# Clamping the second attention on GpSimd, paired score products in the third, later key groups and a new order ahead of the first

## The chip, the cores and the metric

The kernel runs on all 8 NeuronCores of one Trainium2 chip. Each core has a matrix engine (TensorE, PE), a vector engine (VectorE, DVE), an activation engine (ScalarE, ACT), a general engine (GpSimd, POOL) and a sync engine (SyncE, SP) that here only issues DMAs. Each engine runs its own instruction list in order, and lists meet only at semaphores. PE writes into PSUM (8 banks of 512 floats per partition); GpSimd works on SBUF alone. All cores run the same program on their own part of the batch, and nothing passes between them. The metric is the device time of the slowest core, in microseconds. Before the change it was 650.95 us, the median of three runs (649.58 to 669.78).

## The reference

`x` is 32 batches of 128 tokens by 128 dims, `ctx` 32 batches of 77 tokens by 128 dims. Four gated layers follow each other:

```python
x = x + tanh(g_xattn[0]) * L0_xattn(layernorm(x), ctx)   # 16 heads of 8 dims, q, k and v with biases
x = x + tanh(g_ffn[0])   * L0_ffn(layernorm(x))          # 8 experts, each takes its best tokens of all 32 batches
x = x + tanh(g_xattn[1]) * L1_xattn(layernorm(x), ctx)   # 16 heads of 64 dims, both sides normalised again
x = x + tanh(g_ffn[1])   * L1_ffn(layernorm(x))          # butterfly matrices around a gelu
x = x + tanh(g_xattn[2]) * L2_xattn(layernorm(x), ctx)   # self-attention, score maps convolved 3x3 per head
...                                                      # two more expert layers, and a fourth attention
```

In `L2_xattn` the 16 score maps (128x128 per head) of a batch are masked, convolved with a 3x3 kernel that belongs to batch and head, masked again, and go through a softmax. Since the first expert layer chooses tokens over all 32 batches, every core computes `L0_xattn` for all 32 batches and the other layers for its own 4.

## The kernel before, in words

Each engine's program is written by hand; `Stage.wait(engine, name, i, k)` waits until event `name` has been counted so often. There is no planner: the order of the calls in the source is the order of each engine's list.

**First attention** (the first 200 us). Queries and keys are split into three bf16 parts, since the scores are computed as exact products of parts. `front_stats`, `front_rstd`, `front_norm`, `tokens`, `queries`, `split_queries` (DVE, POOL, DVE, PE and ACT, PE and ACT, POOL) make the queries of a *pair* of batches; `queries_in` (SP) copies the parts with 6 DMAs into a ring of 4 slots. The keys of 6 batches are a *group*: `keys(g)` makes them on PE and ACT, `rest_of_keys(e, g)` splits them (group 0 on DVE, the others on POOL) into `kparts`, of which there is one, and `keys_in(g, h)` copies each half with 6 DMAs into `krep`, which has 2 slots. So `rest_of_keys(g)` waits, in `keys_taken`, until the DMAs of group g-1 have landed, and `keys_in(g)` until group g-2 has been used. After the start, all engines run `slot(b, s, u)` for batch b = 0 to 36: in slot b PE computes the scores of batch b, the products for the row maxima of batch b+2 (`maxima_scores`), and the output of batches b-1 and b-2. `KEYS_AT[b]` and `VALUES_AT[b]` say in which slot a group of keys or values is made; both use one PSUM bank, taken in the order `SPARE`. Group g is first needed by `maxima_scores(6g)`, in slot 6g-2. In each slot POOL's first work is `values_of(b)`, for which PE waits in the next slot (`attend(b)`).

Ahead of the slots stands a part written out call by call, different on every engine: the first pairs' queries, the first two key groups, the maxima of batches 0 and 1, and (on DVE) the six small products that fold the gates into the biases `gb`. The statistics of pairs share one set of buffers: `front_stats(s)` waits for `front_norm(s-1)`.

**Second attention** (about 310 to 368 us): 4 batches of 4 chunks of 4 heads. Per chunk PE makes scores, ACT the exponential into `PT1`, DVE clamps it in place (`clip`, 77x512, min and max in one instruction), PE multiplies by the values and by ones, and DVE takes the reciprocal of the sums and multiplies (`normed1`, per half batch). Its `scores` already alternate between a product on rows 0 to 63 of the array and one on rows 64 to 127, into two banks. Meanwhile POOL builds the matrices (`taps`) by which the third attention convolves, with `kernel_bands(i, u)`: five instructions per batch. For the first two batches they are built here, for the others during the third attention.

**Third attention** (about 384 to 490 us): 4 batches s, each in 6 chunks t of 3 blocks of rows; even chunks hold heads 0 to 7 (dims 0 to 63), odd ones heads 8 to 15 (dims 64 to 127). PE's list per chunk: `scores(t)` (3 products of 64 rows by 128 columns), parts of other steps, `convolve(t-1)` (3 products, 384 wide), `turn_maps(t-3)` (3 transposes). Each product is two MATMUL records, since f32 takes two. DVE's list: `keep(t)` (masks the scores out of bank t%2), then `less_max(t-1)` (three instructions). `scores(t)` waits only for `keep(t-2)`, the last user of its bank.

## Time and profile before

| | us |
|---|---|
| median of 3 runs (649.58 to 669.78) | 650.95 |
| the profiled execution, its own time | 652.12 |
| its span on the slowest core (core 1) | 650.3 |
| spans of the 8 cores | 633.1 to 650.3 |
| granted TensorE clock, mean of core 1 | 0.908 |
| first attention on core 1 | to about 197 |
| second attention | about 310 to 368 |
| third attention | about 384 to 490 |

All durations below come from the one profiled execution, whose time is 1.17 us above the median and 1.8 us above its span. A row of a timeline shows start, length, engine, line, operation, output and input, the number of instructions merged into it, and in brackets how long the engine had been idle and what released it. In the profile L1233 and L1237 are the helpers through which all products and all transposes go, so those are told apart by shape.

### The profile page before, as it was taken

What the parts mean: (1) busy time and instruction counts of PE and PEld (TensorE: products, weight loads), DVE (VectorE), ACT (ScalarE), POOL (GpSimd) and SP (SyncE); (2) the same over time, 40 slices, a digit from 0 to 9 for tenths busy, and PEclk for the clock granted to TensorE, in tenths of its full rate; (3) what the DMA queues carried; (4) which work ended last, traced back from release to release, by engine and by line L of the source; (5) the groups of instructions that cost most, each with busy time, mean ns of one, the idle gap of its engine ahead of it and who ended that gap; (6) DMA issues with size and microseconds to landing.
All of it is one profiled execution on the core that took longest, in us unless ns stands there. A gap on an engine that the chain in (4) does not pass through costs nothing.

```text
span 650.3 us, 12667 instructions; the slowest of 8 cores (633.1 to 650.3 us)
## 1 busy us (share of the span) xinstructions
PE 561.8 (86%) x4567; PEld 438.4 (67%) x4567; DVE 404.0 (62%) x1198; ACT 281.0 (43%) x666; POOL 190.4 (29%) x303
## 2 busy tenths in 40 slices
PE   3599969999984878799778679999999998789998
PEld 1377757777763667684566556767677876579897
DVE  5589748999855854458788726654636474774311
ACT  2277737778760543546411222322223214455443
POOL 4555264746320200003900221633010243240000
PEclk9689969999995986999979589998978899799999
DMA  5734433242201342370000250000000000000000
GB/s 147 198 101 110 121 86 103 78 116 79 54 3 37 119 154 68 93 251 2 1 0 2 82 177 1 2 0 2 0 1 2 9 1 2 0 2 1 1 10 8
DMA packets 40263, 36.10 MB, mean 56 GB/s; under 512 B 7773, under 2 KB 33829, under 8 KB 40074
## 3 DMA queue, kind: packets, MB, share of 16 engines
q1 hardware_dynamic: 39770, 34.94, 19.2%
q8 instruction: 37, 0.61, 0.4%
q10 hardware_dynamic: 432, 0.36, 0.2%
q14 instruction: 24, 0.20, 0.1%
HBM read 24.79 MB, written 0.26 MB: 39 GB/s over the span
## 4 chain that ended last, share of the span: by engine, by line
PE 67%; DVE 15%; ACT 5%; issue 4%; DMA 4%; POOL 3%; SPq 1%; DVEq 0%; ACTq 0%; POOLq 0%
PE ps L1233 61%; PE ps L1237 5%; DVE arena L2474 3%; DMA arena<-bfly_dn_dram 2%; ACT arena L833 2%; DMA arena<-bfly_up_dram 1%; DVE x L2436 1%; ACT arena L862 1%; DVE arena L2383 1%; SPq L461 1%; DVE arena L2469 1%; DVE arena L440 1%; DMA arena<-arena 1%; DVE smx L2152 1%; DVE arena L2275 1%
## 5 line engine op out<-in xcount | busy, mean ns | idle before, releaser
L1233 PE MATMUL ps<-arena 128*77 128x128 bf16 (+11 forms) x3500 | 406.4, 299 | 38.2 <-DVE arena L2477 9.9
L1233 PEld LDWEIGHTS ps<-arena 128*128 128x128 f32 (+7 forms) x3500 | 311.8, 152 | 109.2 <-issue 41.7
L833 ACT ACTIVATE arena<-ps 128x128 f32<-128x128 f32 (+6 forms) x195 | 65.4, 364 | 61.6 <-PE ps L1233 30.0
L911 ACT ACTIVATE arena<-ps 77x512 f32<-77x512 f32 x128 | 75.1, 592 | 35.9 <-PE ps L1233 34.5
L1237 PE MATMUL ps<-eye,arena 128*128 128x128 f32 (+3 forms) x294 | 56.4, 294 | 16.9 <-DVE arena L440 9.5
L1237 PEld LDWEIGHTS ps<-eye,arena 128*128 128x128 f32 (+3 forms) x294 | 34.9, 146 | 38.0 <-issue 29.0
L2152 DVE TENSOR_REDUCE smx<-ps 128x6 f32<-128x462 f32 (+1 forms) x96 | 52.0, 571 | 0.7
L2535 DVE TENSOR_TENSOR arena<-ps,arena 128x384 f32<-128x384 f32 x24 | 13.4, 558 | 41.4 <-PE ps L1233 41.4
L1214 ACT ACTIVATE arena<-ps,b 128x256 f32<-128x256 f32 x64 | 26.9, 471 | 25.4 <-PE ps L1233 25.0
L446 POOL TENSOR_TENSOR veps<-mv,eps 128x2 f32<-128x2 f32 (+1 forms) x12 | 2.3, 194 | 120.1 <-DVE mv L434 120.1
L1115 ACT ACTIVATE arena<-ps 128x336 f32<-128x336 f32 (+1 forms) x40 | 12.3, 352 | 48.5 <-PE ps L1237 48.5
L2064 DVE SCALAR_TENSOR_TENSOR x<-ps,comb,x 128x128 f32<-128x128 f32 x32 | 9.7, 346 | 35.6 <-PE ps L1233 35.6
L2474 DVE RECIPROCAL arena<-ps 128x512 f32<-128x512 f32 x8 | 26.8, 3344 | 0.0
L1125 ACT ACTIVATE arena<-arena 128x384 f32<-128x384 f32 x24 | 12.6, 525 | 32.2 <-DVE arena L2539 32.2
L1233 PE MATMUL ps<-w0x,arena 128*77 128x128 f32 (+1 forms) x128 | 24.7, 306 | 1.7 <-ACT arena L833 0.4
L1233 PE MATMUL ps<-hTall,arena 128*128 128x256 f32 x96 | 25.3, 397 | 0.9 <-ACT hTall L1056 0.9
L440 DVE TENSOR_SCALAR arena<-x,f_mv,f_rs 128x128 f32<-128x128 f32 x32 | 12.0, 416 | 22.2 <-POOL f_rs L448 22.2
L1233 PE MATMUL ps<-arena,w0x 128*128 128x256 f32 (+2 forms) x44 | 20.3, 554 | 6.1 <-DMA b<-b_dram 5.2
L2861 POOL TENSOR_TENSOR arena<-band,kern 128x768 f32<-128x768 f32 x12 | 18.2, 1514 | 22.1 <-PE ps L1233 21.4
L1233 PEld LDWEIGHTS ps<-w0x,arena 128*77 128x77 f32 (+1 forms) x128 | 17.3, 176 | 9.0 <-ACT arena L833 7.4
L1028 ACT ACTIVATE arena<-ps 128x258 f32<-128x258 f32 (+1 forms) x24 | 10.9, 456 | 25.2 <-PE ps L1233 24.9
L1066 ACT ACTIVATE arena<-ps 77x512 f32<-77x512 f32 x16 | 8.6, 588 | 29.1 <-PE ps L1233 29.1
(279 smaller groups left out, 765.2 us busy)
## 6 DMA issues: line engine op xcount, KB each, us to landing
arena<-arena SPq DMA_DIRECT2D x96, 64.0 KB, 2.0
arena<-arena SPq DMA_DIRECT2D x54, 57.8 KB
arena<-w_dram SPq DMA_DIRECT2D x8, 256.0 KB, 3.1
arena<-w_dram SPq DMA_DIRECT2D x1, 2048.0 KB, 8.6
arena<-bfly_up_dram SPq DMA_DIRECT2D x7, 256.0 KB, 3.2
arena<-bfly_dn_dram SPq DMA_DIRECT2D x7, 256.0 KB, 2.7
x<-x_dram SPq DMA_DIRECT2D x3, 512.0 KB, 5.3
arena<-wkv_dram SPq DMA_DIRECT2D x1, 1024.0 KB, 8.6
```

What stands on the lines that cost most here:

```text
L440: e.tensor_scalar(dst(u), src(u), mvs[0:rows, u, 0:1], rs[0:rows, u:u + 1], ALU.subtract, ALU.mult)\
L833: e.activation(out_, in_, ACT.Copy).then_inc(s[name], 1)
L911: e.activation(PT0[0:NT, b % 2, 4 * k:4 * k + 4, :].rearrange("p h q -> p (h q)"), ps[0:NT, st_bank(b, k), :], ACT.Exp, scale=HD ** -0.5). ...
L1115: a = e.activation(dst, src, ACT.Copy)
L1125: e.activation(m, m, ACT.Exp, scale=HD ** -0.5).then_inc(l2x["p"], 1)
L1214: a = e.activation(h1_3[:, n % 2, c, :], ps[:, 2 * (n % 2) + b, (c % 2) * 2 * P:(c % 2 + 1) * 2 * P], ACT.Relu, bias=b1_3[:, n, c:c + 1])
L1233: return e.matmul(o_, lhsT, rhs, start=start, stop=stop)
L1237: return e.transpose(o_, in_, eye[0:n, 0:n])
L2152: e.tensor_reduce(smx0[:, b % 2, 2 * p0:2 * p1], ps[:, k, 0:(p1 - p0) * 2 * NT].rearrange("p (h t) -> p h t", t=NT), AX.X, ALU.max)\
L2474: e.reciprocal(over_den[:, k, :], ps[:, 6 + k, :]).then_inc(l1x["rden"], 1)
L2535: e.tensor_tensor(m, chunk(2 + c % 2), negm[:, block:block + CH, :], ALU.add).then_inc(s["biased"], 1)
L2861: t(e.tensor_tensor(tap3[:, r].rearrange("p (g j) t -> p g j t", g=NG), over(over(band[:, r, :], 1, 3), 1, NG), over(kernels[:, bt(i, u), ...
```

## The change

Four edits, independent of each other.

1. **Order ahead of the first attention.** DVE: `front_stats(1)` goes ahead of `rest_of_keys(0)`; `front_stats(3)` and the bias products go ahead of the maxima of batch 0; `front_norm(3)` goes behind the maxima of batch 1; `shift_spread(0)` behind `values(0)`. POOL: `front_rstd` of pairs 1, 2 and 3 each one or two steps earlier; `rest_of_keys(1)` behind `split_queries(2)`. PE: `tokens(2)` and `values(0)` ahead of `maxima_scores(0)`. ACT: the tanh of the gates earlier, `shift_turned(0)` behind `queries(2)`. SP: the loads of `gb` and of the shift rows ahead of `keys_in(0, 0)`.
2. **Later key groups.** Groups 3, 4 and 5 are made in slots 10, 16 and 22 instead of 8, 14 and 20; `SPARE` follows.
3. **Clamps.** All 16 `clip` move from DVE to POOL. `kernel_bands(0, 1)` moves from before them to the end of the layer, ahead of POOL's first step of the third attention.
4. **Paired scores.** `scores` of the third attention now makes two chunks (t, t+1) in one go, its products alternating between rows 0 to 63 (into bank 0) and 64 to 127 (bank 1). It stands at the end of iterations 1, 3 and 5 for the next two chunks, and waits for `keep` of both chunks before.

```diff
-SPARE = (("k", 0), ("k", 1), ("v", 0), ("v", 1), ("k", 2), ("v", 2), ("k", 3), ("v", 3), ("v", 4), ("k", 4), ("v", 5), ("k", 5), ("v", 6), ("v", 7))
-KEYS_AT = {6 * g - 10: g for g in range(2, KGROUPS)}
+SPARE = (("k", 0), ("k", 1), ("v", 0), ("v", 1), ("k", 2), ("v", 2), ("v", 3), ("k", 3), ("v", 4), ("k", 4), ("v", 5), ("v", 6), ("k", 5), ("v", 7))
+KEYS_AT = {2: 2, **{6 * g - 8: g for g in range(3, KGROUPS)}}
...
@@ sync
             load("ctx", *LOADS["ctx"])
+            load("gb", *LOADS["gb"])
+            shift_rows(0)
             keys_in(0, 0)
             queries_in(0)
-            shift_rows(0)
-            load("gb", *LOADS["gb"])
...
@@ vector, ahead of the slots
             front_norm(0)
+            front_stats(1)
             rest_of_keys(e, 0)
-            front_stats(1)
             front_norm(1)
             front_stats(2)
             front_norm(2)
-            for part in range(len(A_BANKS)):
-                maxima(0, part)
-            shift_parts(0)
-            shift_spread(0)
-            e.wait_ge(s_w["l0x"], 16 * len(LOADS["l0x"]))
-            values(0)
             front_stats(3)
-            front_norm(3)
-            for part in range(len(A_BANKS)):
-                maxima(1, part)
-            shift_parts(1)
...
+            for part in range(len(A_BANKS)):
+                maxima(0, part)
+            shift_parts(0)
+            e.wait_ge(s_w["l0x"], 16 * len(LOADS["l0x"]))
+            values(0)
+            shift_spread(0)
+            for part in range(len(A_BANKS)):
+                maxima(1, part)
+            shift_parts(1)
+            front_norm(3)
...
@@ tensor, third attention
-            def scores(i, u, c):
+            def scores(i, u, first):
                 s = l2x
-                if c == 0:
+                if first == 0:
                     s.wait(e, "qM", i, u + 1)
                     s.wait(e, "kT", i, u + 1)
-                s.wait(e, "keep", i, NCH * u + c + 1 - 2)
-                group, block = place(c)
-                dims = slice(group * HG * HD, (group + 1) * HG * HD)
+                s.wait(e, "keep", i, NCH * u + first)
                 for n in range(CH):
-                    m = mm(quarter(c % 2, n), qM[dims, u, block + n].rearrange("p h r -> p (h r)"), kT2[dims, u, :])
-                m.then_inc(s["s_ps"], 1)
+                    for c in range(first, first + NG):
+                        group, block = place(c)
+                        dims = slice(group * HG * HD, (group + 1) * HG * HD)
+                        m = mm(quarter(c % 2, n), qM[dims, u, block + n].rearrange("p h r -> p (h r)"), kT2[dims, u, :])
+                        if n == CH - 1:
+                            m.then_inc(s["s_ps"], 1)
...
+            scores(0, 0, 0)
             for s in range(OWN):
                 for t in range(NCH):
-                    scores(*of(s), t)
...
                     for at in lagged(s, t, PT_LAG):
                         turn_maps(*at)
+                    if t % NG == 1 and t + 1 < NCH:
+                        scores(*of(s), t + 1)
+                    elif t % NG == 1 and not last:
+                        scores(*of(s + 1), 0)
...
@@ gpsimd, ahead of the slots
             front_rstd(0)
+            front_rstd(1)
             split_queries(0)
-            front_rstd(1)
+            front_rstd(2)
+            front_rstd(3)
             split_queries(1)
-            front_rstd(2)
+            split_queries(2)
             rest_of_keys(e, 1)
-            split_queries(2)
-            front_rstd(3)
...
@@ gpsimd, second attention
-            for u in range(2):
-                kernel_bands(0, u)
+            kernel_bands(0, 0)
+            for b in range(OWN):
+                for c in range(4):
+                    clip(b, c)
...
             for edge in (0, KP - 1):
                 e.memset(A0[:, :, :, edge], 0.0).then_inc(s_pad, 1)
+            kernel_bands(0, 1)
             l1f.wait(e, "xup", 0, 1)
```

POOL's list from the start to the first `values_of` (L446 and L448 are `front_rstd`, the 128x256 ones `split_queries`, the 128x462 ones `rest_of_keys(1)`). Before:

```order
L446 TENSOR_TENSOR f_ve<-f_mv,eps 128x2
L448 TENSOR_TENSOR f_rs<-f_ve,nhalf 128x2
L478 CAST arena<-arena 128x462
L480 TENSOR_TENSOR arena<-arena 128x462
L482 CAST arena<-arena 128x462
L484 TENSOR_TENSOR arena<-arena 128x462
L2763 TENSOR_TENSOR arena<-arena 128x256
L2765 CAST arena<-arena 128x256
L2767 TENSOR_TENSOR arena<-arena 128x256
L446 TENSOR_TENSOR f_ve<-f_mv,eps 128x2
L448 TENSOR_TENSOR f_rs<-f_ve,nhalf 128x2
L2774 COPY arena<-arena 77x8x8 x2
```

These begin with pair 2's `front_rstd`; pair 3's comes last. The change has them so:

```order
L446 TENSOR_TENSOR f_ve<-f_mv,eps 128x2
L448 TENSOR_TENSOR f_rs<-f_ve,nhalf 128x2
L2761 TENSOR_TENSOR arena<-arena 128x256
L2763 CAST arena<-arena 128x256
L2765 TENSOR_TENSOR arena<-arena 128x256
L2761 TENSOR_TENSOR arena<-arena 128x256
L2763 CAST arena<-arena 128x256
L2765 TENSOR_TENSOR arena<-arena 128x256
L478 CAST arena<-arena 128x462
L480 TENSOR_TENSOR arena<-arena 128x462
L482 CAST arena<-arena 128x462
L484 TENSOR_TENSOR arena<-arena 128x462
```

Here the first two rows are pair 3's, and only then come the splits of pairs 1 and 2 and the keys' split.

POOL's list from the end of the expert layer to the third attention, where L2855 is the clamp, L2864 to L2867 are `kernel_bands`, L2884 the two edge columns, and the last row makes the masked queries of batch 0 (before, `kernel_bands` stood twice in a row ahead of the first L446, with no clamp). The change:

```order
L2864 TENSOR_TENSOR arena<-band,kern 128x768 x3
L2866 TENSOR_TENSOR arena<-arena 128x768
L2867 TENSOR_TENSOR arena<-arena 128x768
L2855 TENSOR_SCALAR arena<-arena 77x512 x16
...
L2884 MEMSET arena 128x36 x2
L2864 TENSOR_TENSOR arena<-band,kern 128x768 x3
L2866 TENSOR_TENSOR arena<-arena 128x768
L2867 TENSOR_TENSOR arena<-arena 128x768
L446 TENSOR_TENSOR veps<-mv,eps 128x2
L448 TENSOR_TENSOR rstd<-veps,nhalf 128x2
L493 TENSOR_TENSOR x<-x,gb 128x256
L2894 TENSOR_TENSOR arena<-arena,hmask 128x1152
```

The second set of matrices now stands between the edge columns and the first layer norm of the third attention.

PE's list in the third attention, two iterations of the first batch (128x128 from arena are scores, 128x384 the convolution, L1237 the transposes). Before:

```order
L1233 MATMUL ps<-arena 128x128 x3
L1233 MATMUL ps<-arena 128x384 x3
L1237 MATMUL ps<-eye,arena 128x128 x3
L1233 MATMUL ps<-arena 128x128 x3
L1233 MATMUL ps<-arena 128x384 x3
```

The change:

```order
L1233 MATMUL ps<-arena 128x384 x3
L1237 MATMUL ps<-eye,arena 128x128 x3
L1233 MATMUL ps<-arena 128x384 x3
L1237 MATMUL ps<-eye,arena 128x128 x3
L1233 MATMUL ps<-arena 128x128 x6
```

Three score products ahead of every convolution have become six ahead of every second one.

## Rows read from the trace of the kernel before

**Rows 1.** The page: the span, and the chain that ended last
```profile
span 650.3 us, 12667 instructions; the slowest of 8 cores (633.1 to 650.3 us)
...
PE 67%; DVE 15%; ACT 5%; issue 4%; DMA 4%; POOL 3%; SPq 1%; DVEq 0%; ACTq 0%; POOLq 0%
```

**Rows 2.** Stretches: from:to, length, busy by engine, granted clock, DMA share, GB/s
```profile
22.60:36.30 13.70, 8.59 (x52) 6.44 (x52) 9.49 (x30) 5.36 (x13) 5.25 (x11) 0.50 0.58 171
84.00:94.30 10.30, 7.73 (x67) 5.93 (x67) 5.28 (x19) 3.17 (x8) 8.40 (x18) 0.50 0.37 94
387.00:484.00 97.00, 95.19 (x450) 65.92 (x450) 52.80 (x110) 24.42 (x69) 26.31 (x18) 0.91 0.00 1
```

**Rows 3.** Timeline of DVE at the start: `front_norm` of pairs 2 and 3
```profile
20.38 1.64 DVE L440 TENSOR_SCALAR arena<-x,f_mv,f_rs 128x128 f32<-128x128 f32 x2 [5.25 <-POOL f_rs L448]
...
29.25 0.61 DVE L440 TENSOR_SCALAR arena<-x,f_mv,f_rs 128x128 f32<-128x128 f32 x2 [2.87 <-POOL f_rs L448]
```

**Rows 4.** Timeline of POOL at the start: the last `front_rstd`
```profile
28.45 0.70 POOL L448 TENSOR_TENSOR f_rs<-f_ve,nhalf 128x2 f32<-128x2 f32 x1
```

**Rows 5.** Timeline of PE: `maxima_scores(2)` and the transpose behind it in slot 0
```profile
30.55 1.28 PE L1233 MATMUL ps<-arena 96*128 96x154 bf16 x8 [3.66 <-DVE smx L2152]
31.88 0.29 PE L1233 MATMUL ps<-eye,arena 128*32 128x128 bf16 x1
```

**Rows 6.** PE in slot 10: `maxima_scores(12)`, then `attend`
```profile
83.97 1.15 PE L1233 MATMUL ps<-arena 96*128 96x154 bf16 x8 [3.44 <-issue]
...
87.92 2.67 PE L1233 MATMUL ps<-arena 77*32 77x128 f32 x36 [2.57 <-POOL arena L2774]
```

**Rows 7.** POOL there: `rest_of_keys(3)` begins, then `values_of(9)`
```profile
84.03 0.57 POOL L478 CAST arena<-arena 128x462 bf16<-128x462 f32 x1 [11.69 <-DMA arena<-arena]
...
87.45 0.41 POOL L2774 COPY arena<-arena 77x64 f32<-77x64 f32 x2
```

**Rows 8.** SP there: the second half of key group 2
```profile
78.25 3.93 SPq L461 DMA_DIRECT2D arena<-arena  x6
```

**Rows 9.** DVE in the second attention: clamps, first reciprocal, a later pair of clamps
```profile
317.55 5.89 DVE L2469 TENSOR_SCALAR arena<-arena 77x512 f32<-77x512 f32 x4 [1.88 <-ACT arena L1066]
323.37 3.34 DVE L2474 RECIPROCAL arena<-ps 128x512 f32<-128x512 f32 x1
...
350.77 0.75 DVE L2469 TENSOR_SCALAR arena<-arena 77x512 f32<-77x512 f32 x2
```

**Rows 10.** The stretch of `kernel_bands(0, 1)`, columns as in rows 2
```profile
316.50:325.20 8.70, 6.21 (x80) 4.08 (x76) 7.65 (x5) 3.24 (x7) 8.29 (x5) 1.00 0.01 2
```

**Rows 11.** POOL's groups by shape, near a clamp in size: busy, mean ns
```profile
L2830 POOL TENSOR_TENSOR arena<-arena 77x512 f32<-77x512 f32 x2 | 2.5, 1269 | 8.0 <-DVE arena L2296 8.0
...
L482 POOL CAST arena<-arena 128x462 bf16<-128x462 f32 x4 | 2.4, 588 | 0.3
```

**Rows 12.** Timeline of POOL ahead of the third attention
```profile
372.44 0.23 POOL L2879 MEMSET arena<- 128x36 f32 x2
377.24 0.19 POOL L446 TENSOR_TENSOR veps<-mv,eps 128x2 f32<-128x2 f32 x1 [4.56 <-DVE mv L434]
```

**Rows 13.** PE: paired scores of the second attention; a chunk of the third, and what follows
```profile
321.82 1.10 PE L1233 MATMUL ps<-arena 64*77 64x128 f32 x16
...
414.77 0.93 PE L1233 MATMUL ps<-arena 64*128 64x128 f32 x6
415.63 1.06 PE L1233 MATMUL ps<-vaug,arena 128*128 128x9 f32 x8
```

**Rows 14.** Third attention: PE's convolution and `less_max` by shape, then DVE's timeline of one turn
```profile
L1233 PE MATMUL ps<-arena 128*128 128x384 f32 x132 | 53.7, 548 | 0.6 <-DVE arena L2528 0.6
L2535 DVE TENSOR_TENSOR arena<-ps,arena 128x384 f32<-128x384 f32 x22 | 12.3, 558 | 39.1 <-PE ps L1233 39.1
...
419.21 0.56 DVE L2535 TENSOR_TENSOR arena<-ps,arena 128x384 f32<-128x384 f32 x1 [1.70 <-PE ps L1233]
420.87 0.55 DVE L2528 TENSOR_TENSOR arena<-ps,arena 128x384 f32<-128x384 f32 x1
```

More of the change, by code:

```diff
@@ L88 @@
 VSLOTS = 3
-SPARE = (("k", 0), ("k", 1), ("v", 0), ("v", 1), ("k", 2), ("v", 2), ("k", 3), ("v", 3), ("v", 4), ("k", 4), ("v", 5), ("k", 5), ("v", 6), ("v", 7))
-KEYS_AT = {6 * g - 10: g for g in range(2, KGROUPS)}
+SPARE = (("k", 0), ("k", 1), ("v", 0), ("v", 1), ("k", 2), ("v", 2), ("v", 3), ("k", 3), ("v", 4), ("k", 4), ("v", 5), ("v", 6), ("k", 5), ("v", 7))
+KEYS_AT = {2: 2, **{6 * g - 8: g for g in range(3, KGROUPS)}}
 VALUES_AT = {4 * v - 3: v for v in range(1, NB // VGROUP)}
-assert [b for b, _ in sorted([(6 * g - 10, g) for g in range(2, KGROUPS)] + [(4 * v - 3, v) for v in range(1, NB // VGROUP)])] == sorted([*KEYS_AT, *VALUES_AT])
+assert [("k", KEYS_AT[b]) if b in KEYS_AT else ("v", VALUES_AT[b]) for b in sorted([*KEYS_AT, *VALUES_AT])] == list(SPARE[3:])
 VROWS = 32
@@ L938, in _ @@
             half_keys_in(e, 0, 1)
+            e.wait_ge(s_w["l0x"], 16 * len(LOADS["l0x"]))
+            e.activation(tg[:, :], tg[:, :], ACT.Tanh).then_inc(s_tanh, 1)
             tokens(1)
             queries(1)
-            e.wait_ge(s_w["l0x"], 16 * len(LOADS["l0x"]))
-            e.activation(tg[:, :], tg[:, :], ACT.Tanh).then_inc(s_tanh, 1)
             keys(1)
             tokens(2)
+            queries(2)
             shift_turned(0)
-            queries(2)
             def slot(b, s, u):
@@ L1425, in _ @@
             keys(1)
-            maxima_scores(0)
+            tokens(2)
             e.wait_ge(s_w["l0x"], 16 * len(LOADS["l0x"]))
             values(0)
-            tokens(2)
+            maxima_scores(0)
+            queries(2)
             shift_turn(0)
-            queries(2)
             maxima_scores(1)
@@ L2198, in _ @@
             front_norm(2)
-            for part in range(len(A_BANKS)):
-                maxima(0, part)
-            shift_parts(0)
-            shift_spread(0)
-            e.wait_ge(s_w["l0x"], 16 * len(LOADS["l0x"]))
-            values(0)
             front_stats(3)
-            front_norm(3)
-            for part in range(len(A_BANKS)):
-                maxima(1, part)
-            shift_parts(1)
             e.wait_ge(s_tanh, 1)
@@ L2215, in _ @@
                 biases(e.tensor_scalar(gb[:, j, :], gb[:, j, :], tg[:, gate:gate + 1], None, ALU.mult))
+            for part in range(len(A_BANKS)):
+                maxima(0, part)
+            shift_parts(0)
+            e.wait_ge(s_w["l0x"], 16 * len(LOADS["l0x"]))
+            values(0)
[4 more added lines that the diff above has]
+            front_norm(3)
             def slot(b, s, u):
@@ L2464, in queries @@
                 e.tensor_copy(qT1[:, c, steps2(i), :], pair(c)).then_inc(l1n["q_dve"], 1)
-            def clip(b, c):
-                probs = PT1[0:NT, b % 2, 4 * c:4 * c + 4, :].rearrange("p h t -> p (h t)")
-                l1x.wait(e, "ex", b, c + 1)
-                e.tensor_scalar(probs, probs, math.exp(LIMIT), math.exp(-LIMIT), ALU.min, ALU.max).then_inc(l1x["p"], 1)
             def normed1(b, k):
@@ L2487, in _ @@
             for b in range(OWN):
-                clip(b, 0)
-                clip(b, 1)
                 if b:
                     normed1(b - 1, 1)
-                clip(b, 2)
-                clip(b, 3)
                 if b:
@@ L2852, in _, with clip @@
             e.tensor_tensor(x[:, 0:OWN, :], x[:, 0:OWN, :], over(gb[:, 1, :], 1, OWN), ALU.add).then_inc(l1n["xb"], 1)
+            def clip(b, c):
+                probs = PT1[0:NT, b % 2, 4 * c:4 * c + 4, :].rearrange("p h t -> p (h t)")
+                l1x.wait(e, "ex", b, c + 1)
+                e.tensor_scalar(probs, probs, math.exp(LIMIT), math.exp(-LIMIT), ALU.min, ALU.max).then_inc(l1x["p"], 1)
             def kernel_bands(i, u):
```

## The prediction

> **What bounds the kernel now.** I read the page's chain first: two thirds of the time that ended last is PE's, 15% DVE's, 4% DMA and 3% POOL [rows 1]. An edit is therefore worth what it takes from PE's own list or from a wait of PE. Next come three stretches, to see in which state PE is where the edits act. In the third attention PE is busy for 95.19 of 97.00 us at a granted clock of 0.91; at the start and in slots 10 and 11 the clock is 0.50, which is 1.2 GHz, and PE has idle time [rows 2]. The waits tell who holds it there. At the start DVE's `front_norm` of pairs 2 and 3 waits 5.25 and 2.87 us for POOL's f_rs [rows 3]; POOL's last f_rs is done only at 29.15 [rows 4], because the keys' split and a queries' split stood ahead of it. PE idles 3.66 us for the maxima behind `front_norm(3)` [rows 5]. In slot 10 it idles twice: 3.44 us for a landing and 2.57 us for `values_of(9)` [rows 6]. In the third attention it idles next to nothing: 0.6 us for `keep` in all, while DVE idles 39.1 us ahead of `less_max` [rows 14].
>
> The sum stands against the profiled execution, 652.12 us, 1.2 above the median; its span is 650.3.
>
> **Edit 1, the start.** DVE's list reached the maxima of batch 1 only after `front_norm(3)`: 2.87 us of wait and 0.61 of work [rows 3]. Both leave that place, since f_rs of pair 3 no longer stands behind the splits and `front_norm(3)` is behind the maxima: 3.5 us, and PE's idle of 3.66 [rows 5] says the same. That is the lower end if only this wait goes. The 5.25 us of pair 2 [rows 3] go too, and with them the maxima of batch 0 come earlier. But DVE now does `front_stats(3)` and the bias products first, and the landing of the first queries does not move much, so less than 5.25 can be had. Walking the new lists with the old durations I get the maxima of batch 1 done at about 25.1 and the transpose of slot 0 at about 25.6 instead of 31.88 [rows 5]: 6.2 us. What moves later: `rest_of_keys(1)` on POOL, to about 24.6 to 28.1, with two `values_of` behind it until about 30, just when slot 1 needs them. SP passes two small loads ahead of the first keys; its later copies have some 3 us in hand. I take -6.0, ends -2 (SP's queue or POOL decides) and -6.5.
>
> **Edit 2, the key groups.** In slot 8 POOL could not start `rest_of_keys(3)` for 11.69 us, since the copies of group 2 were under way; it began at 84.03 and `values_of(9)` came behind it, at 87.45 [rows 7]. With group 3 in slot 10 nothing stands ahead of `values_of(9)`, and the 2.57 us [rows 6] go. The 3.44 us ahead of it stay: `maxima_scores(12)` waits for the second half of group 2, issued by SP from 78.25 to 82.18 [rows 8], and nothing of that is moved. After the two idles the clock was 0.50 for 10.30 us with 7.73 of them PE's [rows 2]. If the second idle goes, part of it may be granted again; I count 0.7, with ends 0 and 2.5 (a third of 7.73). Groups 4 and 5 move likewise; no wait stands there to be taken. Sum -3.3, ends -1.5 (new waits of `maxima_scores` for the later keys) and -5.
>
> **Edit 3, the clamps.** On DVE the first four stretch over 5.89 us and hold the first reciprocal until 323.37; a later pair takes 0.75 [rows 9]. A GpSimd clamp has no row. It reads one tensor, as the cast of 128x462, 588 ns; the two-input form at its own shape takes 1269 ns [rows 11]. I take 0.6, nearest in kind, and keep 1.27 as the end. The first reciprocal then comes about 2.3 us earlier (1.2 by the dear clamp), batches 1 and 2 wait on PE's chain either way, and the last batch gains about the 0.7 us of its last clamps: -3.0. Against it stands `kernel_bands(0, 1)`. Its 8.29 us of POOL [rows 10] lay beside other engines' work. Now they start behind the edge columns, at 372.44 + 0.23 = 372.7, and end at 381.0, where POOL's first layer norm step of the third attention began at 377.24 [rows 12]. So the norm, the queries and PE's first scores come 3.7 us later; both times shift alike with what came before. I take +3.6. Net +0.6, ends -1.0 and +2.5.
>
> A rule against this edit: by the Trainium skill, "GPSIMD Engine Reference", section 4.1, elementwise work belongs on VectorE, since GpSimd is about twice as slow on two inputs, and about at line rate on one; section 8 adds that the two engines share their SBUF interfaces. By the first half this edit is the wrong way round, by the second the cheap clamp is right; the dear and the cheap clamp of the rows bound the same question.
>
> **Edit 4, the pairs.** A chunk's six score records start at 414.77 and the next work at 415.63, so a chunk costs 0.86; the last of them has the length of a lone one, and (0.93 - 0.28)/5 = 0.13 is the spacing [rows 13] (0.28 is about what is left for one record). In the second attention 16 alternating records take 1.10, so a pair comes every (1.10 - 0.28)/7 = 0.117 us [rows 13]: two products in the time of one. Two chunks are 6 such pairs: 5 x 0.117 + 0.28 = 0.87 long, 0.80 to the next start, against 1.72. That saves 0.92 for each of 12 pairs, 11.0 us, where PE has no idle time to lose it in [rows 2]. Those rows of the second attention load 77 columns of weights, these 128. If the loads and not the streams set the 0.117, a load of 128 columns costs 0.117/2 x 128/77 = 0.097, two chunks 12 x 0.097 + 0.08 = 1.25, and the saving is 0.47 x 12 = 5.6: that is the poor end.
>
> The new wait: the pair stands behind `keep` of both chunks before it. `keep(t)` stands on DVE behind `less_max(t-2)`, which starts when the convolution ends and runs, `keep` included, from 419.21 to 421.42, 2.21 us [rows 14]. PE meanwhile has a convolution, 53.7 us for 22 chunks or 2.4 each [rows 14], and two sets of transposes. So `keep` is in time by some tenths, and late where DVE has a step of another layer between. I allow 0.5 in all: -10.5, ends -5 and -12.
>
> **Sum.** 652.1 - 6.0 - 3.3 + 0.6 - 10.5 = 632.9. Forecast: 633.
>
> **Rivals.**
> - *The wait of the pairs stalls PE (slower).* If DVE comes to `keep` a whole turn late, PE waits the 2.21 us [rows 14] at each of 12 pairs: 26.5 more, 659. It decides from (652.1 - 632.9)/12 = 1.6 us a pair. For it: both banks must be free at once, so a chunk of slack is gone. Against it: 39.1 us of idle DVE [rows 14]. 4%.
> - *The loads are serial.* Edit 4 gives 5.6: 638. For it: six loads fill most of each chunk. Against it: the pairs of rows 13 run at twice the rate of single products. 18%. By the Trainium skill, "TensorEngine Tiling (Array Packing)", Key Properties, different tiles can load and multiply in parallel, while a change of tiling mode drains the array; by the first the rich end holds.
> - *The start's gain doesn't come*, since SP's queue or POOL's `values_of` binds in slots 0 and 1: -2 instead of -6, 637. For it: POOL's last split ends within a microsecond of its need. 13%.
> - *The clock takes it back.* Core 1 is the slowest of cores that span 633.1 to 650.3 [rows 1], at a mean clock of 0.91 in the third attention [rows 2]. Denser pairs change what is granted; one more stretch like slot 10's, 10.30 us at half clock, costs about half of the 7.73 busy, 3.9, and two cost 7.7: 637 to 641. 15%. It could also give as much: 7%, about 627.
>
> **Numbers.** My forecast has 43%. 633 is the likeliest sum; from 623 (the clock and most of the rich ends) to 646 (two rivals at once) some 8 in 10 lie. Faster by over 2% means under 637.9; what a measurement can tell from no change lies between that and 664. The forecast and the good clock count as faster (50%), with the start's rival (13%), half of the serial loads and a third of the clock's: 0.77. Some 0.06 of that falls beyond the bound by the terms' own spread: 0.71. Slower by over 2% needs the stalled pairs and a second miss: 0.03. Within 2% is the rest, 0.26, the stalled pairs by themselves among it.
>
> **What would show it.** The transpose of slot 0 at about 25.6. In slot 10 the 3.4 us wait alone, without the one for `values_of`. The first reciprocal about 2.3 us sooner behind the first scores; a clamp of about 0.6 on POOL. `rstd` of the third attention directly behind `kernel_bands`, and PE's first scores later behind the expert layer by about 3.6. A row of 12 score records of about 0.87 us, no PE idle on `keep`, and a third attention some 10 us shorter. The forecast is wrong if that row lasts 1.3, if PE waits at the pairs, or if the late matrices cost more than their 3.6 because the edge columns themselves come later.

## The result and the profile after

In three rounds beside the kernel before, the change took 0.9756 of its time (95% interval 0.9721 to 0.9791), faster by over 2%. Beside the later experiments it was measured again: 0.9759 (0.9717 to 0.9802). The undisturbed executions were 633.4, 633.8 and 638.3 us; the median of all six is 647.94, since in three of them one die (four of the eight cores) ran at a lower clock; such executions are left out of every ratio here, and the profiles of `no_pairs` (die 1 over 1% longer; two of its five long cores below are on the other die) and `loads_back` are of that kind. The forecast was 633 with a range of 623 to 646. The total was right, and by luck: two of its four terms were too large, one had the wrong sign, and the granted clock gave about what they lacked.

The page of the changed kernel; its first row answers [rows 1]:

```profile
span 631.6 us, 12667 instructions; the slowest of 8 cores (621.0 to 631.6 us)
PE 546.3 (86%) x4567; PEld 427.8 (68%) x4567; DVE 397.0 (63%) x1182; ACT 280.8 (44%) x666; POOL 201.2 (32%) x319
...
PE 67%; DVE 14%; ACT 6%; issue 5%; DMA 3%; SPq 3%; POOL 3%; DVEq 0%; POOLq 0%; ACTq 0%
```

PE and the chain look as before; SP's queue has gone from 1% to 3% of the chain. Most of the time is found by comparing stages, core by core. Each number of this table is the median over the 8 cores of one profiled execution, worked out from the starts of PE's records ("conv" is from the first convolution of the third attention to the end of the last):

| us | before | change | change again |
|---|---|---|---|
| transpose of slot 0 at | 31.9 | 29.9 | 30.4 |
| transpose of slot 4 at | 51.0 | 50.1 | 50.3 |
| slot 8 to slot 14 | 36.9 | 35.5 | 34.3 |
| slot 14 to slot 20 | 30.1 | 29.8 | 29.8 |
| transpose of slot 30 at | 182.5 | 179.5 | 177.9 |
| second attention's first scores to the first convolution | 69.3 | 68.4 | 68.1 |
| conv | 95.6 | 89.3 | 89.3 |
| conv, the longest of the 8 cores | 102.3 | 89.5 | 89.4 |
| end, median core | 638.3 | 626.4 | 627.8 |
| end, slowest core | 650.3 | 631.6 | 632.7 |

The median core gained 11.9 us, the slowest 18.7. The conv rows say most of why they differ: before, two of the eight cores took 102 us for conv, with the change none over 90. Those two ended last, at 650.3 and 649.8; the next, core 7, took 95.6 for conv and ended at 645.0. So 5.3 of the 18.7 us are the two long conv stretches. What else sets a core apart lies between slot 30 and the second attention, 126.5 to 134.6 us on the cores of one execution.

**The start.** PE on core 3 (core 1, the core of [rows 5], has the same steps 0.3 to 0.7 us earlier, the wait at 2.56):

```profile
19.20 1.86 PE L1233 MATMUL ps<-w0x,arena 128*77 128x128 f32 x8 [0.40 <-ACT arena L888]
23.51 0.71 PE L1233 MATMUL ps<-arena 96*128 96x154 bf16 x8 [2.46 <-DMA arena<-arena]
...
30.01 0.29 PE L1233 MATMUL ps<-eye,arena 128*32 128x128 bf16 x1 [0.82 <-DVE arena L2173]
```

The 3.66 us of [rows 5] are gone, and 2.46 us of another kind have come, for the landing of the first queries. SP's queue on core 3 up to 19 us (start, length of the issues; L461 are the keys' copies, L752 the queries'):

```profile
6.85 2.76 SPq L717 DMA_DIRECT2D gb<-obias_dram  x2
9.66 1.09 SPq L733 DMA_DIRECT2D arena<-c_shift_dram  x1
10.87 4.58 SPq L461 DMA_DIRECT2D arena<-arena  x6
15.49 3.75 SPq L752 DMA_DIRECT2D arena<-arena  x6
```

The same queue, same core, in the kernel before:

```profile
9.18 4.08 SPq L461 DMA_DIRECT2D arena<-arena  x6
13.31 3.75 SPq L752 DMA_DIRECT2D arena<-arena  x6
```

Core 3 is one of the later cores. On the median core the keys' copies start 0.4 us later (9.2 to 9.6) and the last of the queries' six 1.5 later (16.6 to 18.1), but that one lands 4.8 later, at 23.3 instead of 18.5: from issue to landing it takes 5.0 us where it took 2.0. All six on core 3, before, then with the change:

```profile
DMA to landing us min/median/max: 2.0/2.4/2.6
DMA to landing us min/median/max: 2.8/4.2/4.8
```

The loads that now stand ahead are not small beside a copy of 64 KB (KB each, then us to landing):

```profile
arena<-c_shift_dram SPq DMA_DIRECT2D x1, 462.0 KB, 8.3
gb<-obias_dram SPq DMA_DIRECT2D x1, 320.0 KB, 6.7
```

With 64 KB more for the second part of `gb` they are 846 KB; at the 194 GB/s that core 1 moved from 8 to 24 us that is 4.5 us, an estimate from these rows, and near the 4.8. That their bytes are the reason is argued from this, not shown apart from the issues. In the eight executions with the loads ahead that copy took 5.0 us or more on the median core, in the six with them behind 2.0.

**The clamps and the matrices.** POOL on core 3:

```profile
314.98 1.30 POOL L2855 TENSOR_SCALAR arena<-arena 77x512 f32<-77x512 f32 x2 [1.24 <-ACT arena L1066]
...
364.29 4.57 POOL L2864 TENSOR_TENSOR arena<-band,kern 128x768 f32<-128x768 f32 x3
368.95 1.81 POOL L2866 TENSOR_TENSOR arena<-arena 128x768 f32<-128x768 f32 x1
370.84 1.80 POOL L2867 TENSOR_TENSOR arena<-arena 128x768 f32<-128x768 f32 x1
372.71 0.19 POOL L446 TENSOR_TENSOR veps<-mv,eps 128x2 f32<-128x2 f32 x1
```

A clamp takes 0.65 us (two in 1.30). The matrices run for 8.35 us and the norm's step comes directly behind them; DVE shows the wait:

```profile
373.80 0.60 DVE L440 TENSOR_SCALAR hn<-x,mv,rstd 128x128 f32<-128x128 f32 x2 [5.16 <-POOL rstd L448]
```

In the stretch of the first clamps the first reciprocal starts at 318.39, 5.26 us behind the first score product at 313.13. Before it was 323.37 - 315.82 = 7.55: 2.3 less, as forecast. What PE made of it is seen on cores at full clock throughout, core 4 before and core 1 with the change: the time between the first scores of the second batch and of the third, then to those of the fourth (columns as in [rows 2]). Before:

```profile
315.35:326.76 11.41, 8.21 (x90) 5.82 (x88) 10.87 (x9) 2.15 (x4) 3.23 (x2) 1.00 0.01 1
326.76:337.01 10.25, 8.15 (x89) 5.82 (x89) 9.59 (x9) 2.15 (x4) 0.00 (x0) 1.00 0.01 2
```

The change:

```profile
317.15:326.50 9.35, 8.08 (x92) 5.82 (x90) 8.01 (x4) 2.15 (x4) 2.62 (x5) 1.00 0.01 2
326.50:336.10 9.60, 8.08 (x91) 5.82 (x90) 8.26 (x5) 2.15 (x4) 2.44 (x4) 1.00 0.01 3
```

DVE was busy for 10.87 of 11.41 us. The second batch gained 2.06, the third 0.65, the first 0.85 and the fourth nothing: 3.6 in all, 34.1 to 30.5.

**The pairs.** PE on core 3, columns as in [rows 13]:

```profile
403.31 0.94 PE L1233 MATMUL ps<-arena 64*128 64x128 f32 x12
404.17 0.33 PE L1237 MATMUL ps<-eye,hn 128*128 128x128 f32 x1
404.34 2.10 PE L1233 MATMUL ps<-arena 128*128 128x384 f32 x6
406.28 0.49 PE L1237 MATMUL ps<-eye,arena 128*128 128x128 f32 x3
407.39 1.06 PE L1233 MATMUL ps<-vaug,arena 128*128 128x9 f32 x8 [0.63 <-ACT arena L1115]
```

Two chunks' scores are now 0.94 us for 12 records, and the next work starts 0.86 behind them. Where chunk by chunk each took 0.86 [rows 13], that is 0.86 saved for each of 12 pairs, 10.3 us; one pair lies ahead of the first convolution, so 9.5 of it are in conv. The last row is the first sign of what happened to the rest. PE's waits on core 3 from 382 to 466, total, times, longest:

```profile
PE ps L1233 <- ACT arena L1115: 1.9, 3, 0.6
PE ps L1233 <- ACT oT L833: 1.2, 2, 0.6
PE ps L1237 <- DVE x L2546: 0.9, 1, 0.9
PE ps L1233 <- DVE x L2546: 0.9, 1, 0.9
PE ps L1233 <- DVE arena L2526: 0.8, 1, 0.8
PE ps L1237 <- DVE hn L440: 0.2, 1, 0.2
```

On the same core of the kernel before, from 381 to 478, two were there:

```profile
PE ps L1233 <- DVE x L2548: 0.9, 1, 0.9
PE ps L1237 <- DVE x L2548: 0.9, 1, 0.9
```

The 0.8 is for `keep`, but it is not a wait of the pairs: it is the first convolution's own, and stood there before too. The change, then the kernel before, core 3:

```profile
381.78 1.62 PE L1233 MATMUL ps<-arena 128*128 128x384 f32 x2 [0.84 <-DVE arena L2526]
379.53 2.26 PE L1233 MATMUL ps<-arena 128*128 128x384 f32 x3 [0.60 <-DVE arena L2528]
```

New inside conv are 1.9 + 1.2 + 0.2 = 3.3 us, the same on all eight cores (1.8 of idle became 5.1). 9.5 - 3.3 = 6.2 is most of what conv lost on core 3, 95.6 to 88.75, and what it lost by the medians, 95.6 to 89.3; the remaining 0.7 on core 3 was not taken apart.

### The profile page after: what moved, and what is told of

The parts are those of the page before. It is cut to its first block, busy times and chain, and to the rows that moved or that the text cites. A ratio compares the mean times of both kernels' runs of the same rounds, so it can differ in the third digit from the quotient of the medians.

```text
span 631.6 us, 12667 instructions; the slowest of 8 cores (621.0 to 631.6 us)
## 1 busy us (share of the span) xinstructions
PE 546.3 (86%) x4567; PEld 427.8 (68%) x4567; DVE 397.0 (63%) x1182; ACT 280.8 (44%) x666; POOL 201.2 (32%) x319
## 4 chain that ended last, share of the span: by engine, by line
PE 67%; DVE 14%; ACT 6%; issue 5%; DMA 3%; SPq 3%; POOL 3%; DVEq 0%; POOLq 0%; ACTq 0%
PE ps L1233 62%; PE ps L1237 5%; DVE arena L2476 3%; ACT arena L833 2%; DMA arena<-bfly_dn_dram 1%; DMA arena<-bfly_up_dram 1%; SPq L717 1%; DVE x L2443 1%; ACT arena L862 1%; DVE arena L2390 1%; DMA arena<-arena 1%; DVE arena L2282 1%; DVE arena L440 1%; POOL arena L2864 1%; SPq L461 1%
## 5 line engine op out<-in xcount | busy, mean ns | idle before, releaser
L1233 PE MATMUL ps<-arena 128*77 128x128 bf16 (+11 forms) x3500 | 389.7, 297 | 29.2 <-DVE arena L2479 8.5
L1233 PEld LDWEIGHTS ps<-arena 128*128 128x128 f32 (+7 forms) x3500 | 301.6, 152 | 93.5 <-issue 29.1
L911 ACT ACTIVATE arena<-ps 77x512 f32<-77x512 f32 x128 | 75.1, 591 | 36.2 <-PE ps L1233 34.8
L1237 PE MATMUL ps<-eye,arena 128*128 128x128 f32 (+3 forms) x294 | 55.8, 291 | 12.0 <-DVE arena L440 4.1
L1237 PEld LDWEIGHTS ps<-eye,arena 128*128 128x128 f32 (+3 forms) x294 | 34.6, 145 | 33.5 <-issue 22.6
L446 POOL TENSOR_TENSOR veps<-mv,eps 128x2 f32<-128x2 f32 (+1 forms) x12 | 2.3, 194 | 81.9 <-DVE mv L434 81.8
L1233 PE MATMUL ps<-hTall,arena 128*128 128x256 f32 x96 | 26.6, 412 | 0.9 <-ACT hTall L1056 0.9
L1115 ACT ACTIVATE arena<-ps 128x336 f32<-128x336 f32 (+1 forms) x40 | 12.3, 353 | 33.3 <-PE ps L1237 33.0
L2864 POOL TENSOR_TENSOR arena<-band,kern 128x768 f32<-128x768 f32 x12 | 18.1, 1504 | 17.4 <-PE ps L1233 16.8
L1028 ACT ACTIVATE arena<-ps 128x258 f32<-128x258 f32 (+1 forms) x24 | 10.9, 456 | 26.0 <-PE ps L1233 25.6
L836 ACT ACTIVATE arena<-ps,b 128x256 f32<-128x256 f32 (+3 forms) x37 | 15.4, 461 | 13.1 <-PE ps L1233 13.1
L1155 ACT ACTIVATE arena<-ps 128x512 f32<-128x512 f32 (+1 forms) x16 | 8.7, 542 | 27.4 <-PE ps L1233 27.4
## 6 DMA issues: line engine op xcount, KB each, us to landing
arena<-w_dram SPq DMA_DIRECT2D x1, 2048.0 KB, 10.5
```

The lines of the kernel that those rows point to most:

```text
L836: e.activation(out_, in_, ACT.Identity, bias=bias).then_inc(s[name], 1)
L911: e.activation(PT0[0:NT, b % 2, 4 * k:4 * k + 4, :].rearrange("p h q -> p (h q)"), ps[0:NT, st_bank(b, k), :], ACT.Exp, scale=HD ** -0.5). ...
L1115: a = e.activation(dst, src, ACT.Copy)
L1233: return e.matmul(o_, lhsT, rhs, start=start, stop=stop)
L1237: return e.transpose(o_, in_, eye[0:n, 0:n])
L2864: t(e.tensor_tensor(tap3[:, r].rearrange("p (g j) t -> p g j t", g=NG), over(over(band[:, r, :], 1, 3), 1, NG), over(kernels[:, bt(i, u), ...
```

## The experiments

All ratios are to the kernel before, measured beside it.

**1. The pairs alone, and all but the pairs.** `pairs_only` is the kernel before with edit 4; `no_pairs` the changed one with the old `scores`:

```diff
+                    scores(*of(s), t)
...
-                    if t % NG == 1 and t + 1 < NCH:
-                        scores(*of(s), t + 1)
-                    elif t % NG == 1 and not last:
-                        scores(*of(s + 1), 0)
```

> The kernel before with the fourth edit alone. Theory A: the pairs take 10.3 us off PE's list (12 pairs of chunks, 1.72 to 0.86 us each), but PE then waits some 4.5 us in new places (the copies of the turned maps on ACT 1.9, the turned output on ACT 1.2, the mask step 0.8, small ones 0.6), so from the first convolution to the last the median core goes from 95.6 to 89.3 us, and the kernel's ratio is about 0.985 to 0.99. Rival B: the shorter third attention of the changed kernel came from its other edits or from the granted clock: then that stretch stays above 93 us here, and the ratio is above 0.993. Rival C: pairs by themselves save their full 10.3: 85.3 us, ratio 0.984 or lower.

> The changed kernel with its scores of the third attention unpaired again. Theory A: the stretch between the first and the last convolution is back at 95.6 us on the median core, all else as in the changed kernel, ratio to the kernel before about 0.985 to 0.99. Rival B (the gain there is not the pairs'): it stays at 89 to 91 us, ratio 0.976.

Measured: 0.991 (0.9867 to 0.9953) and 0.9953 (0.9912 to 0.9994). conv is 88.7 us on the median core with the pairs alone, with the same new waits; theory A holds for the stretch, B and C fall. Without the pairs nothing is left at 89; but it did not simply go back to 95.6. Three cores took 95.5, five 101. The two lengths differ by the granted clock. Two cores of `no_pairs`, one of the first kind and one of the second, from 400 to 425 us (length, PE, PEld, DVE, ACT, POOL busy, clock, DMA, GB/s), core 1 first, then core 0:

```profile
400.00:425.00 25.00, 25.00 (x135) 17.88 (x134) 14.70 (x27) 6.89 (x20) 11.25 (x8) 1.00 0.00 1
```

```profile
400.00:425.00 25.00, 25.00 (x127) 17.76 (x128) 14.33 (x27) 6.84 (x20) 9.71 (x6) 0.93 0.00 1
```

Core 0's timeline shows the same work in two speeds:

```profile
405.55 2.10 PE L1233 MATMUL ps<-arena 128*128 128x384 f32 x6
...
408.76 1.95 PE L1233 MATMUL ps<-vaug,arena 128*128 128x9 f32 x16
410.57 0.47 PE L1233 MATMUL ps<-w2x,hT 128*128 128x128 f32 x2
410.88 3.80 PE L1233 MATMUL ps<-arena 128*128 128x384 f32 x6
```

A convolution of 2.10 us takes 3.80 behind a run of 16 narrow products, PE never idle in between. Unpaired traces have it on 7 of 16 cores (2 before, 5 here), two or three times a core, each time in or right behind such a run of 16. The same run stands on the other nine cores, and in the paired kernel, without a fall; so the run alone does not decide it, and what does is open. With the pairs and the old places of `attend`, 80 core traces of ten profiled executions (two of the change, and of the other experiments all but `attend_later` and `all_three`) have conv at or below 89.7 us. So the pairs are worth 6.3 to 6.9 us on a core without these stretches and 12 to 13 on one with them; before, the slowest core was one of these, in `no_pairs` it was not (core 5, conv 95.5).

The two totals do not add up to the change: 0.9% and 0.5% against 2.4%. The edits do not depend on each other in the source, but at the total they are not independent. In its profile `pairs_only` came to slot 30 1.1 us later than the kernel before and took 1.4 us longer from the second attention's first scores to the first convolution, where edit 4 changes nothing (granted clock 0.81 against 0.85 in that stretch), and `no_pairs` had five long cores where the kernel before had two. That the clock is the whole of the gap is not shown.

**2. The matrices spread between the clamps.** One of the five instructions behind every second clamp (a clamp covers a chunk of four heads):

```diff
-            kernel_bands(0, 0)
+            kernel_bands(0, 0)
+            later = band_steps(0, 1)
             for b in range(OWN):
                 for c in range(4):
                     clip(b, c)
+                    if c % 2:
+                        next(later, None)
...
-            kernel_bands(0, 1)
```

> The changed kernel with the second set of matrices spread, one instruction (1.5 to 1.8 us) behind each second pair of clamps, instead of all five ahead of the third attention's layer norm. Theory A: they delay the norm by their place: from the last score product of the second attention to the first of the third the median core goes from 33.5 back to about 30 us, 3 us off the total, and the second attention itself stays at 32.1 us. Rival B: POOL's clamps are late by each instruction put between them, and the second attention grows by what the gap shrinks; the total stays. Rival C: the gap is set by PE or DVE and stays at 33.5.

> The kernel with the second set of matrices spread, once more beside the changed kernel. Theory A: 3 us below it, ratio lower by 0.0045. Rival B: its ratio of 0.9671 was that low by the cores' clocks of that call; it comes out equal.

Measured: 0.9671 (0.9586 to 0.9756) and, beside the change, 0.9714 (0.9675 to 0.9754) against 0.9759. From the last scores of the second attention to the first of the third 30.5 us both times instead of 33.5, the second attention itself no longer. Rival B falls: POOL's gaps are long enough. The 3.0 us of the stages are shown; at the total the two intervals overlap.

**3. The clamps back on DVE**, with both sets of matrices ahead of the second attention, as before.

```diff
-            kernel_bands(0, 0)
-            for b in range(OWN):
-                for c in range(4):
-                    clip(b, c)
+            for u in range(2):
+                kernel_bands(0, u)
...
-            kernel_bands(0, 1)
```

> The changed kernel with the clamps on DVE again and both sets of matrices at their old place. Theory A: from the first score product of the second attention to the first of the third the median core takes 66.6 us as in the kernel before, 1 more than the changed kernel's 65.6, and 4 more than the 62.7 with the matrices spread: the clamps on GpSimd are worth 4.0, the late matrices cost 3.0. Rival B: the clamps are worth the 3.0 of the forecast: 65.7. Rival C: nothing, 62.7.

Measured: 0.9801 (0.9758 to 0.9844). From the second attention's first scores to the third's, by the medians: 67.3 us; with the change 65.9, with the matrices spread 62.6 and 61.8 (here the medians of the second attention and of the gap behind it, added, since on some cores the first score records are missing). That would make the clamps worth 4.7 to 5.5 us and the late matrices 3.3 to 4.1, but the medians mix clocks: with the clamps on DVE every core had a stretch below full clock in the first three batches. On the cores at full clock from the first scores of the second attention to its last, the same stretch is 64.6 us before (cores 4 and 6), 64.0 with the change and 60.9 to 61.2 with the matrices spread. So the clamps on GpSimd are worth 3.4 to 3.7 us, the late matrices cost 2.8 to 3.1, and Theory A's 4.0 and 3.0 are near.

**4. SP's two loads back** behind the first keys and queries, DVE's bias products behind `front_norm(3)`:

```diff
-            load("gb", *LOADS["gb"])
-            shift_rows(0)
             keys_in(0, 0)
             queries_in(0)
+            shift_rows(0)
+            load("gb", *LOADS["gb"])
```

> The changed kernel with SP's loads of gb and the shift rows again behind the copies of the first keys and queries, and DVE's bias products behind the norm of pair 3. Theory A: those two loads made the first keys' copies start at 10.9 instead of 8.4 us and the first queries' at 15.5 instead of 12.7, which took from the new start most of its gain: the transpose of slot 0 comes at about 27.2 instead of 29.9 us on the median core, and the total falls by 1 to 3 us. Rival B: later steps (the queries' copies of pairs 1 to 3, POOL's splits) bind, and slot 2's transpose stays at 40 to 41 us whatever slot 0 does; total unchanged.

Measured: 0.9765 (0.9671 to 0.9858), too wide to tell. Slot 0's transpose at 27.9, slot 4's at 49.3, slot 30's at 177.9 us (change: 29.9, 50.1, 179.5; again: 30.4, 50.3, 177.9). The loads cost 2 us at slot 0 and 1 at slot 4; the rest is not resolved by this run alone. PE no longer waits for the first queries, and slot 0 is still 2.3 us behind the forecast 25.6.

**5. The old start, and the start with the loads back, beside the change.** `old_start` undoes edit 1 on all engines; `spread_loads` has the edits of 2 and 4 together.

> The changed kernel with its first edit undone: all five engines have the old order ahead of the first attention. Theory A: slot 0's transpose is back at 31.9 instead of 29.9 us on the median core, but by slot 4's it stands only 0.9 us behind the changed kernel (51.0 against 50.1), because the half clock lasts longer after the new start: the edit is worth about 1 us, ratio 0.977 to 0.98. Rival B: the 6.0 us of the forecast are there, then the ratio is 0.984 or more. Rival C: less than nothing, ratio below 0.975.

> The changed kernel with the second set of matrices spread between the clamps and SP's two loads and the bias products back at their old place; the products by the values stay as in the change. Theory A: 3.0 and about 1.6 us add up, the median core near 620 to 621, ratio some 0.007 below the changed kernel's of the same call. Rival B: the loads' part is lost in the clock of slots 0 to 10, then it equals the kernel with the matrices spread alone.

> The changed kernel itself, as the measure for the three others on the same chip: ratio 0.972 to 0.979. The stretch between the first and the last convolution of the third attention stays at 88.7 to 89.6 us on all eight cores (no stretch of half clock behind its first 20 us), if the unpaired one's two lengths (95.5 and 101) are the clock's.

Measured side by side in five rounds: old start 0.9757 (0.9717 to 0.9797), change 0.9759 (0.9717 to 0.9802), spread and loads 0.9663 (0.9626 to 0.97). The new start is worth nothing that can be measured; theory A's 1 us is not excluded. What it gains in slot 0 is 0.9 us by slot 4, and by slot 10 SP's queue decides. The second half of key group 2 is issued on core 0 in `old_start`, in the change, and in `spread_loads`:

```profile
74.68 3.93 SPq L461 DMA_DIRECT2D arena<-arena  x6
```

```profile
75.33 3.93 SPq L461 DMA_DIRECT2D arena<-arena  x6
```

```profile
73.15 3.93 SPq L461 DMA_DIRECT2D arena<-arena  x6
```

`maxima_scores(12)` waits for these copies. From core to core they start up to 5 us apart; the medians are 75.2, 75.7 (75.4 for the change again) and 73.4, and 75.0 in `loads_back`. The new start issues them no sooner. In `spread_loads` SP's row of copies is forward, and there the transpose of slot 30 came at 176.0 us, against 177.9 for the change and 178.2 for the old start beside it; that the loads' place does this is likely, not shown, as `loads_back` itself is only 0.4 ahead of the change again.

**6. The old slots of the key groups.**

```diff
-KEYS_AT = {2: 2, **{6 * g - 8: g for g in range(3, KGROUPS)}}
+KEYS_AT = {6 * g - 10: g for g in range(2, KGROUPS)}
```

> The changed kernel with the key groups again in slots 8, 14 and 20. Theory A: what the later groups gave is the wait for POOL's values in slot 10 and some slower clock behind it: between the transposes of slots 8 and 14 the median core goes from 35.5 back to about 36.7 us, and PE again idles some 2 us for values_of(9); between slots 14 and 20 from 29.8 back to 30.1. Rival B: with the new start the wait does not come back, and the stretch stays at 35.5. Rival C: the edit was worth the 3.3 us of the forecast on every core: 38.8.

Measured: 0.9763 (0.9721 to 0.9805). Slots 8 to 14 take 36.9, 14 to 20 30.7, and slot 30 comes at 182.75, 3.25 behind the change. Theory A. The other traces agree: slot 30 comes at 176.0 to 179.9 in the eleven executions with the later groups, at 182.5 to 183.6 in the three without. PE's waits from 60 to 130 on the slowest core have the one for `values_of` again:

```profile
PE ps L1233 <- issue: 4.3, 2, 3.6
PE ps L1233 <- POOL arena L2772: 2.5, 1, 2.5
```

The changed kernel has of these only the first kind:

```profile
PE ps L1233 <- issue: 2.7, 1, 2.7
```

The total does not show 3 us, against 0.9756 and 0.9759; intervals of 0.004 on either side are 2.7 us each, and which core is slowest is decided further on.

**7. The products by the values one chunk later**, to let ACT's copy come in time.

```diff
-        ATTEND = {3: (0,), 4: (1, 2), 5: (3,)}
+        ATTEND = {4: (0, 1), 5: (2, 3)}
```

> The changed kernel with the four quarters of each batch's products by the values in chunks 4 and 5 (two each), not 3, 4 and 5. Theory A: the pairs took the cover from PE's wait for ACT's copy of the last turned maps (0.63 us three times); one chunk later the copy is there, so that wait goes and the stretch between the first and the last convolution falls from 89.3 to about 87.4 us. Rival B: the wait is the sign of a balance (ACT or DVE is the bound there), and it comes back elsewhere, in the mask step or the outputs: 89 us. Rival C: the steps that depend on the attended values come later and hold x for the next batch: 90 us or more.

> The changed kernel with three edits of its order: the matrices spread between the clamps, SP's two loads and the bias products back, the products by the values one chunk later. Theory A: the three are independent, 3.0, about 1.5 and 1.9 us: the median core near 620 and the ratio near 0.966. Rival B: the gain at the start is taken back by the half clock that follows it, ratio 0.967 to 0.97.

Measured: 0.9807 (0.9755 to 0.9859) and 0.9703 (0.9656 to 0.9751), against 0.9759 for the change and 0.9663 for the same edits without this one: no gain, and the intervals overlap too much to call it a loss. PE's waits in the first, core 0, from 380 to 467:

```profile
PE ps L1237 <- DVE hn L440: 1.9, 1, 1.9
PE ps L1233 <- ACT oT L833: 1.2, 2, 0.6
```

The 1.9 us for L1115 are gone, and for the last norm 1.9 stand where 0.2 stood, as rival C has it. conv is 88.2 us on three cores and 90.4 on five, whose clock was 0.94 from 440 to 467 where core 3 had 1.00. Core 0 shows one fall, in the last batch:

```profile
455.50 1.95 PE L1233 MATMUL ps<-vaug,arena 128*128 128x9 f32 x16
...
457.75 3.88 PE L1233 MATMUL ps<-arena 128*128 128x384 f32 x6
```

So with the narrow products moved the half clock came back on five cores. Their run is no longer than the 16 that the change has without a fall; what brings the fall is open.

The best version is `spread_loads`: 0.9663, against 0.9759 for the change beside it (0.9626 to 0.97 and 0.9717 to 0.9802, which do not overlap).

## Why the prediction was right in its total, and where not

- **Edit 1, -6.0, was wrong**: it is worth nothing that can be measured (0.9757 without it, 0.9759 with it). The step that failed is "the landing of the first queries does not move much": it moved by 4.8 us on the median core, 18.5 to 23.3. I had "two small loads" ahead of the first keys; they are 846 KB, and of the 4.8 us only some 1.5 are the later issue and some 3.0 the longer way from issue to landing. Slot 0 came 2.0 us earlier, at 29.9 and not at 25.6; with the loads back it came at 27.9, so 2.3 us of the walk were wrong for another reason, not taken apart. Of the rival on SP's queue the direction was right and its -2 still too much: the wait at slot 10 takes the rest. "SP's later copies have some 3 us in hand" failed there, since slot 10 waits for these copies (2.7 us on core 3).
- **Edit 2, -3.3, was right** for the stage: 3.25 us at slot 30 (4.85 against the change's second execution). The wait for `values_of` went and the one for the landing stayed (2.7 us on core 3), as the walk through [rows 6] to [rows 8] had it. The total does not resolve it.
- **Edit 3, +0.6, had the wrong sign**. A clamp of 0.65 was foreseen as 0.6, the first reciprocal 2.3 us earlier as 2.3. At full clock the clamps gained 3.4 to 3.7, forecast 3.0, and the late matrices cost 2.8 to 3.1, forecast 3.6: net -0.6 (64.6 to 64.0). The step that failed is "batches 1 and 2 wait on PE's chain either way": counted from 0 as there, they gained 2.06 and 0.65, as DVE had been busy for 10.87 of 11.41 us in batch 1. Of the 2.3 at the first reciprocal PE kept 0.85, and the last batch gained next to nothing and not 0.7. By the Trainium skill, "GPSIMD Engine Reference", section 4.1, a one-input operation runs about at line rate there, and a two-input one about twice as slow; this trace agrees as far as 0.65 us for 77x512 stands beside 1.27 for the two-input form [rows 11]. Two of these clamps took 0.75 on DVE [rows 9].
- **Edit 4, -10.5, was right in its mechanism and too large**, 6.3 to 6.9 on a core without half clock stretches. The serial loads fell: 12 records took 0.94 us, forecast 0.87, and 1.25 if serial. By the Trainium skill, "TensorEngine Tiling (Array Packing)", Key Properties, different tiles load and multiply in parallel; the trace agrees with 0.11 us a pair. The term that was mis-sized is the 0.5 us allowed for new waits: 3.3. I had looked only at the wait that the edit writes, `keep`, which gave nothing. The scores ahead of every chunk had also been what PE did while ACT copied the turned maps and the turned output; with half of them gone these were late by 0.6 us, five times.
- **The clock** was carried as a rival of either sign. It gave: some 5.5 to 6.7 us on the cores with the half clock stretches, the slowest of the kernel before among them. In the profiles that is 5.3 of the slowest core's 18.7 us, where the median core gained 11.9. The ratio is 15.9 us (0.0244 of 651). That a sum with two terms too large, one of the wrong sign and none for the clock of the third attention came out at the measured time is luck.

## What to carry to other kernels

When an edit shortens the bottleneck engine's list, ask of each other engine what it did under the removed time; the new waits are theirs, not only the one that the edit adds. A load that is put ahead of a copy is priced by its bytes and by when the copy lands, not only by its issue: here the last of six copies was issued 1.5 us later and landed 4.8 later. And a long independent piece of work belongs in the gaps of an engine between short steps, one instruction at a time, not ahead of a step on the path.

## What the runs showed of the hardware

Conv had its longer length on 7 of 16 core traces with single score products, and on none of 80 with pairs and the products by the values in their old places, though PE had more idle time with the pairs (5.1 us against 1.8); ahead of some 398 us there was half clock with pairs too (0.77 from 376 to 398 on core 3 of the change). In the core looked at the fall came behind 16 narrow products (128x9) with PE never idle: the convolution went from 2.10 to 3.80 us at once. The same 16 stand in the other traces without a fall. Idle time was no guide to where the clock fell here. Two products in different halves of the array's rows, 64x128 with 128 columns of weights each, started every 0.11 us as one pair, the time of one alone.
